# First inputs of the last LSTM formed in its preparation, and the tables loaded in two parts

## The chip, the cores and the metric

The kernel runs on one core of a Trainium2 chip. Its time is the device time of one execution, in microseconds (us). The engines are TensorE (PE, with PEld for its weight loads), VectorE (DVE), ScalarE (ACT), GpSimd (POOL) and SyncE (SP), which issues the DMAs. Each runs its own list of instructions in order, and they meet at semaphores.

## The reference, cut to what matters

The input x is 64 batches of 128 x 128 in fp32. Four layers follow one another, each after a layer norm and each added to x: a graph network with small LSTMs over windows, a layer of eight experts of which two count, a graph network in the eigenvectors of a Laplacian, and a last LSTM over all 128 time steps. The change touches the last one and the first load of all.

```python
def _L1_ffn_ref(x, U_i, V_i, b_i, U_f, V_f, b_f, U_c, V_c, b_c, U_o, V_o, b_o):
    xt = jnp.swapaxes(x, 0, 1)
    xi = xt @ U_i + b_i          # likewise xg with U_c, xo with U_o
    ...
    def step(carry, xs):
        h, c = carry
        i_t = jax.nn.sigmoid(xi_t + h @ V_i)
        g_t = jnp.tanh(xg_t + h @ V_c)
        o_t = jax.nn.sigmoid(xo_t + h @ V_o)
        c_new = h * c + i_t * g_t
        h_new = o_t * jnp.tanh(c_new)
        return ((h_new, c_new), h_new)
```

The f gate isn't used. A step needs the output of the step before it.

## The kernel before

**The start.** The first block holds only SP: it loads `adj` and the constant tables `tab` (128 rows of 2,757 columns; the first 256 are the identity, padded with zeros, the next ones small masks) and waits for both. The block's end is a barrier for all engines. The next block scales the adjacency matrix (`L181` to `L225`), the one after it reduces it to a tridiagonal matrix in 126 steps (`L241` to `L357`); there SP issues the loads of x, of the weights and of the small parameters (`load_others`). In both blocks TensorE also multiplies the identity with the tables' first 512 columns (`L183`, `L249`), into a bank that nobody reads. The other columns are first read when the bisection is set up (`L401` and on).

**The last LSTM's preparation** (`last_lstm`, first block). x is normalized with `scale` and `shift`, transposed, and kept as `XN[d, t, b]`. There are 16 groups of 4 batches, taken in 4 rounds of `STREAMS` = 4 groups. In a round VectorE writes the four buffers `xh` (`L1730`), 16 instructions; TensorE transposes each group into a PSUM bank (`L1711`); ScalarE copies each bank to `XN` (`L1720`). VectorE begins a round when all transposes of the round before are done. After the rounds VectorE scales the three gates' `U3`, `V3` and `b3` (the c gate by 2, since tanh is formed from a sigmoid). SP stores x to DRAM (`aside`) and loads it back as `RES`, with the time steps along the partitions.

**The LSTM's steps** (second block). PSUM's banks 0 to 2 and 3 to 5 are two halves (`gates`), each with the three gates' sums for `AHEAD` = 8 steps of 64 batches. A sum is the input product U·x (`L1772`), plus the bias as a product of one row with `ones_row` (`L1776`), plus the recurrent product V·h (`L1801`). Ahead of the first step TensorE forms the first half's inputs, 12 pieces of 256 columns (`PIECES`), six with `U3` and six with `b3`. In each step it then makes the three recurrent products of 64 columns, one or two pieces for the other half, and a product of the identity with part of `XN` (`L1808`) that nobody reads, 384 columns wide in the first six steps and 256 afterwards. ScalarE takes the sigmoids (`L1830`, `L1832`) and the tanh (`L1834`), VectorE the rest (`L1857` to `L1869`). Every fp32 product is two matmul instructions in the profile, a transpose is one. A turn is 16 steps: the first is written out, the other seven are a loop.

VectorE opens this block with five memsets (`L1839` to `L1843`); `prep` lets TensorE begin the inputs, `h_ready` the steps.

Of the kernel before, what the change touches and what calls it, by code (L numbers as in the profile page):

```python
# [20 lines left out]
N = 128  # L21
# [13 lines left out]
GROUP = 4  # L35
# [1637 lines left out]
def last_lstm(nc, ctx, psum, bank, X, scale, shift, prm, ident, aside, out):  # L1673
# [5 lines left out]
    with ExitStack() as own:  # L1679
# [2 lines left out]
        XN = sb("XN", [N, N + AHEAD, B])  # L1682
        RES = sb("RES", [N, N // 2, DIM])
        U3, V3, b3 = sb("U3", [N, 3 * N]), sb("V3", [N, 3 * N]), sb("b3", [1, 3 * N])
        x_stored, first_back, others_back = sem("stored"), sem("fback"), sem("oback")
        FIRST = AHEAD
        with ExitStack() as inner:
            isb = lambda n, shape: inner.enter_context(nc.sbuf_tensor("lstm_" + n, shape, F32))
# [3 lines left out]
            with nc.Block() as block:  # L1692
                @block.sync
                def _(sp):
                    sp.dma_start(aside, X[:]).then_inc(x_stored, 16)
                    sp.wait_ge(x_stored, 16)
                    back = aside.rearrange("(q s) b d -> s b q d", s=2)
                    for q, done in ((slice(0, FIRST), first_back), (slice(FIRST, N // 2), others_back)):
                        for s in range(2):
                            sp.dma_start(RES[s * B:(s + 1) * B, q, :], back[s][:, q, :]).then_inc(done, 16)  # L1700

                @block.tensor
                def _(pe):
                    pe.sem_inc(xt_ready, 1)
                    with pe.Fori(0, GROUPS // STREAMS) as i:
                        for j in range(STREAMS):
                            pe.wait_ge(xh_ready, i * STREAMS + j + 1)
                            pe.wait_ge(xn_kept, i * STREAMS + 1)
                            for b in range(GROUP):
                                at = slice(b * N, (b + 1) * N)  # L1710
                                mm = T.transpose(bank[j][:, at], xh[j][:, at], ident)  # L1711
                            mm.then_inc(xt_ready, 1)

                @block.scalar
                def _(a):
                    a.sem_inc(xn_kept, 1)
                    with a.Fori(0, GROUPS // STREAMS) as i:
                        for j in range(STREAMS):
                            a.wait_ge(xt_ready, i * STREAMS + j + 2)
                            S.activation(flip(XN, i * STREAMS + j), bank[j][:, :].rearrange("d (b t) -> d b t", t=N),  # L1720
                                         ACT.Copy).then_inc(xn_kept, 1)

                @block.vector
                def _(v):
                    with v.Fori(0, GROUPS // STREAMS) as i:
                        for j in range(STREAMS):
                            v.wait_ge(xt_ready, i * STREAMS + 1)
                            for b in range(GROUP):
                                n = (i * STREAMS + j) * GROUP + b
                                op = V.tensor_scalar(xh[j][:, b * N:(b + 1) * N],  # L1730
                                                X[:, bass.ds(n, 1), :].rearrange("p a d -> p (a d)"),
                                                scale[:, bass.ds(n, 1)], shift[:, bass.ds(n, 1)],
                                                ALU.mult, ALU.add)
                            op.then_inc(xh_ready, 1)
                    for k, gate in enumerate("ico"):
                        f = 2.0 if gate == "c" else 1.0
                        w = slice(k * N, (k + 1) * N)
                        V.tensor_scalar(U3[:, w], prm["U_" + gate], f, None, ALU.mult)
                        V.tensor_scalar(V3[:, w], prm["V_" + gate], f, None, ALU.mult)
                        V.tensor_scalar(b3[:, w], prm["b_" + gate], f, None, ALU.mult)  # L1740

        STEPS = 2 * AHEAD
        PAIRS = STEPS // 2
# [1 line left out]
        state = sb("state", [N, STEPS, B])  # L1745
        sig = [sb(f"sig{j}", [N, 3, B]) for j in range(2)]
        t1, u, cell, tcell = (sb(n, [N, B]) for n in ("t1", "u", "cell", "tcell"))
        ones_row = sb("ones_row", [1, GW])

        gates, rows = [psum[:, 0:3, :], psum[:, 3:6, :]], bank[6:8]  # L1750
        (prep, z_ready, o_ready, sig_ready, sigo_ready, t1_ready, u_ready, c_ready, tc_ready, h_ready,
# [9 lines left out]
        with nc.Block() as block:  # L1761
            @block.tensor
            def _(pe):
# [21 lines left out]
                def to_rows(pair, k):  # L1785
# [1 line left out]
                    T.transpose(rows[k % 2][:, 0:N], state[:, 2 * (k % PAIRS):2 * (k % PAIRS) + 2, :].rearrange("d a b -> d (a b)"),  # L1787
                                ident)\
                        .then_inc(rows_ready, 1)

                for k, part, side in PIECES:
                    inputs(0, 0, k, part, side)

                def turn(i, first):
                    for j in range(STEPS):
# [41 lines left out]
            def _(v):  # L1837

                V.memset(cell[:], 0.0)  # L1839
                V.memset(t1[:], 0.0).then_inc(t1_ready, 1)  # L1840
                V.memset(ones_row[:], 1.0)  # L1841
                V.memset(XN[:, N:N + AHEAD, :], 0.0).then_inc(prep, 1)  # L1842
                V.memset(state[:, STEPS - 1, :], 0.0).then_inc(h_ready, 1)  # L1843

# [82 lines left out]
def build(nc, ins, out):  # L1927
    ctx = ExitStack()
    with ctx:
# [35 lines left out]
        with nc.Block() as block:  # L1965
            @block.sync
            def _(sp):
                sp.dma_start(adj[:], ins["adj"]).then_inc(loaded, 16)
                sp.dma_start(tab[:], ins["tables"]).then_inc(loaded, 16)
                sp.wait_ge(loaded, 32)  # L1970

        def load_others(sp):
            for k in range(4):
# [4 lines left out]
            for n in small:  # L1978
                source = ins[n].partition_broadcast(N) if n in SPREAD else ins[n]
                sp.dma_start(p[n][:], source).then_inc(small_loaded, 16)  # L1980

        prm = {"Wr": p["Wr"][:], "br": p["L0_ffn_br"][:], "gamma": p["L0_ffn_gamma"][:], "beta": p["L0_ffn_beta"][:],
               "iota8": tb("iota8"), "b2rep": p["b2rep"][:], "W1": p["W1"], "W2": p["W2"], "b1": p["b1"]}
# [84 lines left out]
```

## Time and profile before

| | us |
|---|---|
| median of 3 runs | 1923.24 (1922.48 to 1924.72) |
| the profiled execution's own time | 1930.45 |
| its span, first to last instruction | 1928.7 |
| PE busy | 1698.1 (88%) |
| DVE busy | 1296.7 (67%) |
| ACT busy | 932.6 (48%) |
| POOL busy | 280.2 (15%) |
| first instruction of VectorE | 7.38 |
| the LSTM's preparation, from VectorE's first instruction to the next block's first | 1586.07 to 1609.67 |
| first recurrent product | 1624.78 |

The profiled execution is one of its own, some 7 us longer than the median. All places below are counted from its first instruction. The granted clock is the share of its full speed of 2.4 GHz that TensorE was given: 1.00, or 0.50 for 1.2 GHz.

### The profile page before, as it was taken

The numbers are of one execution on the slowest core, as the hardware profiler recorded it, in microseconds if no ns is written. First come the engines' busy times: TensorE is split into PE (matmuls) and PEld (weight loads), VectorE is DVE, ScalarE is ACT, GpSimd is POOL, SyncE is SP. The second block draws the span as 40 slices with busy tenths as digits, with TensorE's granted clock in tenths as the row PEclk, the third lists the DMA queues.
The fourth block names the chain that finished last, engine by engine and source line by source line (L and its number), as shares of the span: only waits on it lengthen the run. The fifth ranks groups of instructions, "written<-read, shape, count | busy, mean of one in ns | idle before, by whom it ended". The sixth has DMA issues, their size and how long they took to land. (4 is left out here: it accounts for less than half of the span.)

```text
span 1928.7 us, 28159 instructions
## 1 busy us (share of the span) xinstructions
PE 1698.1 (88%) x7147; PEld 1045.3 (54%) x7147; DVE 1296.7 (67%) x5406; ACT 932.6 (48%) x2523; POOL 280.2 (15%) x652
## 2 busy tenths in 40 slices
PE   7999999986557787899866999999999778999998
PEld 3444666642222343222363777777776555666666
DVE  5777665679878878798567898884146463444444
ACT  3884665666323333323222666666666643333332
POOL 1222222210000000000020333333333100000000
PEclk9999997898778888899957999999999886999999
DMA  6000000000000000000100000000000016000000
GB/s 180 1 1 1 2 2 1 1 1 0 0 0 0 1 1 1 0 1 0 44 0 1 1 0 0 0 0 0 0 0 1 1 44 131 12 11 14 19 11 22
DMA packets 22959, 24.43 MB, mean 13 GB/s; under 512 B 1861, under 2 KB 20041, under 8 KB 22089
## 3 DMA queue, kind: packets, MB, share of 16 engines
q1 hardware_dynamic: 22856, 23.34, 4.6%
q8 instruction: 31, 0.51, 0.1%
q14 instruction: 72, 0.58, 0.1%
HBM read 14.95 MB, written 8.39 MB: 12 GB/s over the span
## 5 line engine op out<-in xcount | busy, mean ns | idle before, releaser
L1343 PE MATMUL psum<-wide,Wih 128*128 128x512 f32 (+1 forms) x504 | 325.1, 762 | 90.8 <-DVE win_o L1399 55.0
L1618 PEld LDWEIGHTS psum<-Whh,hT 128*128 128x128 f32 x2048 | 248.4, 192 | 61.7 <-issue 55.8
L1618 PE MATMUL psum<-Whh,hT 128*128 128x128 f32 x2048 | 249.3, 275 | 0.0
L1601 PE MATMUL psum<-wide,Wih 128*128 (+1 forms) x516 | 242.7, 593 | 1.1 <-PEq L1525 1.1
L1343 PEld LDWEIGHTS psum<-wide,Wih 128*128 128x128 f32 x504 | 104.0, 211 | 221.4 <-issue 102.1
L1649 ACT ACTIVATE scaled<-psum,weight 128x128 f32<-128x128 f32 x512 | 145.9, 369 | 125.9 <-PE psum L1618 125.9
L249 PE MATMUL psum<-tab 128*128 128x512 f32 x320 | 181.5, 654 | 0.0
L1670 POOL TENSOR_TENSOR total<-total,scaled 128x512 f32<-128x512 f32 x112 | 142.6, 1273 | 244.6 <-ACT scaled L1649 244.6
L1635 ACT ACTIVATE hT<-psum,b 128x512 f32<-128x512 f32 x258 | 167.5, 697 | 6.8 <-PE psum L1601 5.8
L1346 PE MATMUL psum<-win_o,Whh 128*128 128x512 f32 (+1 forms) x288 | 137.9, 562 | 0.0
L1346 PEld LDWEIGHTS psum<-win_o,Whh 128*128 128x128 f32 x288 | 61.0, 212 | 117.3 <-issue 117.3
L1601 PEld LDWEIGHTS psum<-wide,Wih 128*128 128x128 f32 x516 | 88.5, 191 | 64.1 <-issue 64.0
L1801 PEld LDWEIGHTS psum<-lstm_state,lstm_V 128*128 128x128 f32 x768 | 100.7, 194 | 39.8 <-DVE lstm_state L1867 33.5
L1801 PE MATMUL psum<-lstm_state,lstm_V 128*128 128x64 f32 x768 | 108.6, 278 | 10.1 <-DVE lstm_state L1867 10.1
L1830 ACT ACTIVATE lstm_sig<-psum 128x128 f32<-128x128 f32 x128 | 35.5, 277 | 154.4 <-PE psum L1801 154.3
L1377 ACT ACTIVATE win_i<-win_c 128x512 f32<-128x512 f32 (+1 forms) x72 | 41.8, 583 | 131.5 <-DVE win_c L1413 101.7
L1857 DVE SCALAR_TENSOR_TENSOR lstm_u<-lstm_sig 128x64 f32<-128x64 f32 x128 | 28.8, 225 | 110.8 <-ACT lstm_sig L1830 110.8
L513 DVE TENSOR_TENSOR prod<-P,coef 128x128 f32<-128x128 f32 x320 | 92.7, 290 | 8.7
L1491 POOL COPY wide<-moe_xsel 128x512 f32 x16 | 10.1, 632 | 594.4 <-ACT moe_xsel L1482 594.4
L1002 DVE BATCH_NORM_STATS2 stats<-x 128x6 f32<-128x128 f32 x192 | 39.4, 278 | 75.5 <-ACT x L1654 75.3
L277 ACT ACTIVATE coef<-coef 128x1 f32<-128x1 f32 x126 | 48.7, 387 | 82.8 <-DVE P L324 82.7
L266 PEld LDWEIGHTS psum<-P,coef 128*128 128x128 f32 x250 | 47.6, 200 | 75.8 <-ACT coef L280 42.4
(540 smaller groups left out, 3077.7 us busy)
## 6 DMA issues: line engine op xcount, KB each, us to landing
aside<-x SPq DMA_DIRECT2D x1, 4096.0 KB, 11.8
out<-lstm_RES SPq DMA_DIRECT2D x16, 256.0 KB, 3.4
lstm_RES<-aside SPq DMA_DIRECT2D x2, 1792.0 KB, 18.7
tab<-in_tables SPq DMA_DIRECT2D x1, 1378.5 KB, 5.7
Wih<-in_Wih SPq DMA_DIRECT2D x1, 1024.0 KB, 5.1
Whh<-in_Whh SPq DMA_DIRECT2D x1, 1024.0 KB, 7.2
Wih<-in_W SPq DMA_DIRECT2D x1, 1024.0 KB, 5.9
Whh<-in_W SPq DMA_DIRECT2D x1, 1024.0 KB, 8.0
```

The costliest lines, as they stand in the source:

```text
L249: T.matmul(bank[3][:, 0:columns], ident, tab[:, 0:columns], start=True, stop=True)
L266: T.matmul(nxt, col(YC).to_broadcast([N, N]), Q_[:, t + 2:N], start=True, stop=False)\
L277: S.activation(col(NORM), head(t), ACT.Sqrt, bias=col(REST), scale=head(t)).then_inc(s["norm_ready"], 1)
L513: c(V.tensor_tensor(prod[:], P[:, seg, j:j + 2, :], coef[:, k, :, :, :].rearrange("p a l s -> p a (l s)"), ALU.mult))
L1343: mm = T.matmul(bank[4 * j + gate][:, 0:cols], wih[:, w], at(p, batches, count, i * 2 + j, s), start=True, stop=s == 0)
L1346: mm = T.matmul(bank[4 * j + gate][:, 0:cols], whh[:, w], act[j][O][:, 0:cols], start=False, stop=True)
L1601: T.matmul(bank[2 * (n % 2) + c][:, :], prm["W1"][:, e * HIDDEN + c * N:e * HIDDEN + (c + 1) * N], xnT[:, bass.ds(g, 1), :].rearrange("p a ...
L1618: mm = T.matmul(bank[4 + e % 2][:, at], hT[e % 2][c][:, at], prm["W2"][:, w:w + DIM], start=c == 0, stop=c == 1)
L1635: S.activation(hT[n % 2][c][:], bank[2 * (n % 2) + c][:, :], ACT.Gelu, bias=prm["b1"][:, e * 2 + c:e * 2 + c + 1]).then_inc(gelu_ready, 1)
L1649: op = S.activation(scaled[e % 2][:, at], bank[4 + e % 2][:, at], ACT.Copy, scale=weight[:, bass.ds(g * GROUP + b, 1), e:e + 1] .rearrange ...
L1670: G.tensor_tensor(total[:], total[:], scaled[e % 2][:], ALU.add).then_inc(added, 1)
L1801: mm = T.matmul(gates[half][:, k, place * B:(place + 1) * B], V3[:, w], state[:, (j - 1) % STEPS, :], start=False, stop=True, skip_group_c ...
```

## The change

Two things are changed.

In the LSTM's preparation, the bias of the first eight steps is put into banks 0 to 2 by three products of 512 columns (with `start=True`), ahead of the first transposes. The transposes go to banks 3 to 6 (`EARLY`). After each later round, and after the last eviction, TensorE adds the input products of the round before: for each gate one product over 8 steps x 16 batches = 128 columns. `U3` and `b3` are formed for this by ScalarE at the block's start, `ones_row` by VectorE. TensorE's loop over the rounds is written out. Bank j is written again when its own eviction is over. The 12 pieces ahead of the first step are gone from the second block, and so is its memset of `ones_row`.

At the start, `tab` is loaded in two parts: the first 512 columns (`GW`) in the first block, the rest at the end of `load_others`, with a wait of SP for it.

```diff
+        ones_row = sb("ones_row", [1, GW])
+        EARLY = range(3, 3 + STREAMS)
...
                 def _(pe):
                     pe.sem_inc(xt_ready, 1)
-                    with pe.Fori(0, GROUPS // STREAMS) as i:
+                    PART = STREAMS * GROUP
+
+                    def first_inputs(part):
+
+                        for k in range(3):
+                            batches = slice(part * PART, (part + 1) * PART)
+                            T.matmul(psum[:, k, :].rearrange("d (a b) -> d a b", b=B)[:, :, batches],
+                                     U3[:, k * N:(k + 1) * N], XN[:, 0:AHEAD, batches],
+                                     start=False, stop=False, skip_group_check=True)
+
+                    pe.wait_ge(ones_set, 1)
+                    pe.wait_ge(doubled, 1)
+                    for k in range(3):
+                        T.matmul(psum[:, k, :], b3[:, k * N:(k + 1) * N], ones_row[:], start=True, stop=False,
+                                 skip_group_check=True)
+                    for i in range(GROUPS // STREAMS):
                         for j in range(STREAMS):
                             pe.wait_ge(xh_ready, i * STREAMS + j + 1)
-                            pe.wait_ge(xn_kept, i * STREAMS + 1)
+                            if i:
+                                pe.wait_ge(xn_kept, (i - 1) * STREAMS + j + 1)
                             for b in range(GROUP):
                                 at = slice(b * N, (b + 1) * N)
-                                mm = T.transpose(bank[j][:, at], xh[j][:, at], ident)
+                                mm = T.transpose(bank[EARLY[j]][:, at], xh[j][:, at], ident)
                             mm.then_inc(xt_ready, 1)
+                        if i:
+                            first_inputs(i - 1)
+                    pe.wait_ge(xn_kept, GROUPS)
+                    first_inputs(GROUPS // STREAMS - 1)
...
                 def _(a):
-                    a.sem_inc(xn_kept, 1)
+                    for k, gate in enumerate("ico"):
+                        f = 2.0 if gate == "c" else 1.0
+                        w = slice(k * N, (k + 1) * N)
+                        S.activation(b3[:, w], prm["b_" + gate], ACT.Copy, scale=f)
+                        op = S.activation(U3[:, w], prm["U_" + gate], ACT.Copy, scale=f)
+                    op.then_inc(doubled, 1)
...
                 def _(v):
+                    V.memset(ones_row[:], 1.0).then_inc(ones_set, 1)
...
-                        V.tensor_scalar(U3[:, w], prm["U_" + gate], f, None, ALU.mult)
                         V.tensor_scalar(V3[:, w], prm["V_" + gate], f, None, ALU.mult)
-                        V.tensor_scalar(b3[:, w], prm["b_" + gate], f, None, ALU.mult)
...
-                for k, part, side in PIECES:
-                    inputs(0, 0, k, part, side)
...
-                V.memset(ones_row[:], 1.0)
...
                 sp.dma_start(adj[:], ins["adj"]).then_inc(loaded, 16)
-                sp.dma_start(tab[:], ins["tables"]).then_inc(loaded, 16)
+                sp.dma_start(tab[:, 0:GW], ins["tables"][:, 0:GW]).then_inc(loaded, 16)
                 sp.wait_ge(loaded, 32)
...
+            sp.dma_start(tab[:, GW:], ins["tables"][:, GW:]).then_inc(tables_loaded, 16)
+            sp.wait_ge(tables_loaded, 16)
```

## Rows read from the trace of the kernel before

**Rows 1.** The page's chain that ended last, by line.

```profile
PE psum L1801 5%; PE psum L1776 3%; PE psum L1808 3%; PE psum L1772 2%; ACT lstm_sig L1830 0%; ACT lstm_tcell L1834 0%; DVE lstm_cell L1861 0%; DVE lstm_u L1857 0%; DVE lstm_state L1867 0%; PE psum L1787 0%; DVEq L1866 0%; DVEq L1860 0%; DVE lstm_XN L1842 0%; DVE lstm_ones_row L1841 0%; DVE lstm_RES L1849 0%
```

**Rows 2.** SP's waits, 0 to 60 us: total us, times, longest.

```profile
SPq L1965 <- DMA tab<-in_tables: 5.3, 1, 5.3
```

**Rows 3.** DMA issues: count, KB each, median us to landing.

```profile
lstm_RES<-aside SPq DMA_DIRECT2D x2, 256.0 KB, 4.1
tab<-in_tables SPq DMA_DIRECT2D x1, 1378.5 KB, 5.7
...
adj<-in_adj SPq DMA_DIRECT2D x1, 64.0 KB, 1.9
```

**Rows 4.** Timeline of the first 30 us: start us, duration us, what, [idle before].

```profile
7.38 0.17 DVE L195 MEMSET ones<- 128x128 f32 x1 [7.38 <-PEq L1965]
...
18.31 0.34 PEld L249 LDWEIGHTS psum<-tab 128*128 128x128 f32 x1 [0.52 <-issue]
...
19.17 0.34 PEld L249 LDWEIGHTS psum<-tab 128*128 128x128 f32 x1 [0.52 <-issue]
```

**Rows 5.** Timeline of the LSTM's preparation.

```profile
1585.57 0.33 SPq L1695 DMA_DIRECT2D aside<-x  x1
1586.07 4.20 DVE L1730 TENSOR_SCALAR lstm_xh<-x,scale,shift 128x128 f32 x16 [1.00 <-PEq L1704]
1587.25 0.72 PEld L1711 LDWEIGHTS psum<-tab,lstm_xh 128*128 128x128 f32 x4 [11.59 <-DVE lstm_xh L1730]
1588.50 4.12 ACT L1720 ACTIVATE lstm_XN<-psum 128x512 f32 x4 [5.89 <-PE psum L1711]
1591.70 4.19 DVE L1730 TENSOR_SCALAR lstm_xh<-x,scale,shift 128x128 f32 x16 [1.43 <-PE psum L1711]
1605.37 3.94 ACT L1720 ACTIVATE lstm_XN<-psum 128x512 f32 x4 [1.51 <-PE psum L1711]
1608.14 0.21 DVE L1740 TENSOR_SCALAR lstm_b<-L_ffn_b_o 1x128 f32<-1x128 f32 x1
```

**Rows 6.** Timeline from the second block's start to step 0.

```profile
1609.67 0.11 DVE L1839 MEMSET lstm_cell<- 128x64 f32 x1 [1.32 <-PEq L1692]
1609.72 1.28 ACT L1830 ACT_TABLE_LOAD   x1 [0.41 <-PEq L1692]
1609.90 0.48 DVE L1841 MEMSET lstm_ones_row<- 1x512 f32 x1
1610.44 0.48 DVE L1842 MEMSET lstm_XN<- 128x512 f32 x1
1610.98 1.22 PE L1772 MATMUL psum<-lstm_XN,lstm_U 128*128 128x256 f32 x2 [3.07 <-DVE lstm_XN L1842]
1624.78 1.54 PE L1801 MATMUL psum<-lstm_state,lstm_V 128*128 128x64 f32 x6
1625.93 0.28 ACT L1830 ACTIVATE lstm_sig<-psum 128x128 f32<-128x128 f32 x1 [14.93 <-PE psum L1801]
```

**Rows 7.** Timeline of SP's issues, 30 to 60 us: the last.

```profile
43.03 1.50 SPq L1980 DMA_DIRECT2D b2rep<-in_b2rep  x1
```

**Rows 8.** One line's instructions: ns min/median/max, first and last start.

```profile
L401 DVE TENSOR_TENSOR P<-eabs,tab x3: 285/291/293, 415.2 to 425.1; 128x128 f32<-128x128 f32 x3
```

**Rows 9.** Busy time by stretches of 2 us; PEclk is the granted clock.

```profile
18.00:20.00 2.00, 2.00 (x3) 0.67 (x2) 1.32 (x9) 0.39 (x1) 0.90 (x4) 0.50 0.53 134
...
1594.00:1596.00 2.00, 2.00 (x9) 1.39 (x9) 1.89 (x8) 1.88 (x2) 0.00 (x0) 0.50 0.62 266
...
1598.00:1600.00 2.00, 1.14 (x8) 0.84 (x8) 2.00 (x9) 0.94 (x2) 0.00 (x0) 1.00 0.39 118
...
1620.00:1622.00 2.00, 2.00 (x5) 1.00 (x4) 0.00 (x0) 0.00 (x0) 0.00 (x0) 0.50 1.03 153
```

**Rows 10.** The chain in order of time: start us, us, what.

```profile
1636.55 0.61 PE psum L1801 x6
...
1673.77 0.61 PE psum L1801 x6
```

More of the change, by code:

```diff
@@ L1684, in last_lstm @@
         U3, V3, b3 = sb("U3", [N, 3 * N]), sb("V3", [N, 3 * N]), sb("b3", [1, 3 * N])
-        x_stored, first_back, others_back = sem("stored"), sem("fback"), sem("oback")
+        ones_row = sb("ones_row", [1, GW])
+        x_stored, first_back, others_back, ones_set, doubled = (
+            sem("stored"), sem("fback"), sem("oback"), sem("ones"), sem("doubled"))
+        EARLY = range(3, 3 + STREAMS)
         FIRST = AHEAD
@@ L1719, in _ @@
                             a.wait_ge(xt_ready, i * STREAMS + j + 2)
-                            S.activation(flip(XN, i * STREAMS + j), bank[j][:, :].rearrange("d (b t) -> d b t", t=N),
+                            S.activation(flip(XN, i * STREAMS + j),
+                                         bank[EARLY[j]][:, :].rearrange("d (b t) -> d b t", t=N),
                                          ACT.Copy).then_inc(xn_kept, 1)
@@ L1747, in last_lstm @@
         t1, u, cell, tcell = (sb(n, [N, B]) for n in ("t1", "u", "cell", "tcell"))
-        ones_row = sb("ones_row", [1, GW])
         gates, rows = [psum[:, 0:3, :], psum[:, 3:6, :]], bank[6:8]
@@ L1968, in _ @@
                 sp.dma_start(adj[:], ins["adj"]).then_inc(loaded, 16)
-                sp.dma_start(tab[:], ins["tables"]).then_inc(loaded, 16)
+                sp.dma_start(tab[:, 0:GW], ins["tables"][:, 0:GW]).then_inc(loaded, 16)
                 sp.wait_ge(loaded, 32)
+        tables_loaded = sem("tables_loaded")
         def load_others(sp):
```

## The prediction

> **What bounds the kernel now.** The page comes first, for the chain that ended last: the last LSTM holds most of it, with its recurrent products (L1801), the input products (L1772), the bias products (L1776) and the filler products (L1808) [rows 1]. Two stretches feel the change: the start, where nothing but SP works, and the LSTM's preparation with the beginning of its steps. For the start I read SP's waits, the DMA issues and the timeline [rows 2 to 4]. SP waits 5.3 us for the tables; adj has long landed; VectorE's first instruction stands at 7.38 us and everything later hangs on it. So the table load is on the path, byte for byte. For the LSTM I read the timeline of both blocks [rows 5, 6]. The preparation runs in four rounds. VectorE normalizes 16 batches in 4.2 us and waits 1.43 us until TensorE has transposed the last of them (xh has one buffer for each group of a round), so a round is 5.63 us (1586.07 to 1591.70) and VectorE and TensorE set it in turn. ScalarE's evictions run beside and end at 1605.37 + 3.94 = 1609.31, 1 us after VectorE's last scaling (1608.14 + 0.21). The next block starts at 1609.67; TensorE then forms the first eight steps' inputs alone from 1610.98 to 1624.78, while the other engines wait.
>
> **The start.** The change loads 512 of the tables' columns first: 128 x 512 x 4 B = 256 KB in place of 1378.5 KB. From issue to landing adj's 64 KB took 1.9 us and the whole table 5.7 us [rows 3]. A straight line between the two gives 1.9 + 192 x (3.8 / 1314.5) = 2.5 us for 256 KB; the one 256 KB read there is, of lstm_RES in pieces of 512 B beside larger transfers, took 4.1 us. I take 3.0, nearer to the line, since here too the queue is empty. Gain 2.7 us, between 1.6 (4.1 us) and 3.8 (1.9 us). The other 1122 KB move into the next block, behind 25 issues on SP's queue, the last of them at 43.03 us [rows 7]; with 5.7 us for the whole table they land near 50 us, and the first reader of those columns is L401 at 415.2 us [rows 8]. SP's new wait has nothing behind it but the block's end, which comes after 400 us. The x load is issued earlier by the same 2.7 us. Price nothing; if that cover were gone, 5.7 us at most.
>
> **Taken out of the LSTM block.** Before, 15.11 us pass from the block's first instruction (1609.67) to the first recurrent product (1624.78) [rows 6]. The 24 matmuls (2 for each product, 0.575 us apart) go. The ones_row memset, 0.54 us until the next one begins, moves to the preparation. What stays ahead of step 0 is four memsets: 1.33 us less 0.54 = 0.79, and a semaphore, 0.85 in all. ScalarE's table load (1.28 us from the start) then ends at 1.33 and the first sigmoid comes 1.15 after step 0's products begin (1624.78 to 1625.93), at 2.0: still covered. Removed: 14.26 us.
>
> **Put ahead of round 0.** ScalarE forms U3 and b3 in six copies before it is needed for evictions. The nearest row is its 128 x 128 activation of 0.28 us [rows 6]; with a little between them 0.3 each, 1.8 in all, from 1585.57 (SP's issue marks the block's start [rows 5]) to 1587.4. The ones_row memset is done by 1586.1, earlier. Then TensorE makes three bias products of 512 columns, six matmuls, and all transposes stand behind them on its queue. At the low clock that the granted clock shows here (0.50, 1.2 GHz) [rows 9], 512-column matmuls of L249, also at 0.50, begin 0.85 us apart (18.31, 19.17) [rows 4, 9]; 6 x 0.85 = 5.1 us. Half of that, 2.6, would be the high level; twice the 256-column interval, 6 x 1.15 = 6.9, is the upper bound. I take 5.1, the same column count. TensorE is free at 1592.5. By then VectorE's four groups (ready by 1590.8) are waiting and the 16 transposes go back to back. A group of four has its weight loads in 0.72 us and frees ScalarE 1.25 us after it begins [rows 5]; I take 0.93 for a group, 3.7 for the round (2.9 to 5.0), and 0.2 until VectorE goes on. It restarts at 1596.4 instead of 1591.70: 4.7 us late, with bounds from adding the ends, 2 to 7.5. Nothing absorbs this, since VectorE can't write xh before all four groups are transposed, and a later round is as long as it was.
>
> **Between the rounds.** Products of part 0, 1 and 2 are six matmuls of 128 columns each, behind a round's transposes. At 0.93 / 4 = 0.23 us they take 1.4 us. From VectorE's restart to TensorE's next transpose there are 1.2 us (1586.07 to 1587.25), so the first group begins 0.2 late and the others catch up, because a group takes TensorE 0.93 and VectorE 1.05. Price nothing; without that cover 0.2 to 1 us a round, inside the bounds below. The new wait on xn_kept is for an eviction of the round before: long done.
>
> **At the end.** The last products need the last eviction. TensorE ends its transposes near 1608.2 in the old times, part 2 takes it to 1609.6, so it is TensorE and not the eviction (1609.31) that comes last by 0.3; part 3 adds 1.4. The block ends 1.7 us later than by the eviction alone. Bounds: 0.7 (products at the high clock, queue free) to 3.0 (strided reads in runs of 16 elements cost double; no row shows them). The six VectorE scalings that leave (0.14 us apart) were behind the eviction's cover and give nothing.
>
> **Sum.** LSTM: 14.26 - 4.7 - 1.7 = 7.9 us (ends 3.8 and 11.6). With the start's 2.7 (1.6 to 3.8) it is 10.6 us. The profiled execution took 1930.45 us for a span of 1928.7, which is 7.2 above the median of 1923.24. On its own time the sum gives 1919.9; the work that changes is the same in every execution, so I take the 10.6 from the median: 1912.6 us.
>
> **The clock.** This is the open part. It was 0.50 while TensorE transposed in round 1, 1.00 in a part of round 2, and 0.50 again from about 1611 to 1634, although TensorE was busy all the time (2.00 of 2.00 us in 1620 to 1622) [rows 9]. Half the matmuls of that stretch are bias products with one active row. Only after three steps of recurrent, input and filler products did it rise. Those three steps lasted 1624.78 to 1636.55, 11.8 us, where three at the high level are 7.0 (the next 16 steps take 37.22 us, from 1636.55 to 1673.77, 2.33 each [rows 10]): 4.8 us, also paid before. I take it as paid again.
> The Trainium skill, "TensorE: Matmul & The Clock Gate" (Part 1, what is actually happening), says the gate is throttled by default and sustained activity releases it. Taken plainly it would release the clock during the 5.1 us of bias products. By it the sum would be 10.6 + about 1.7 there + 4.8 in the steps = 17.1 us. The stretch of 1611 to 1624 speaks against the plain form, in this trace.
>
> **Rivals.**
> A, clock high when the steps begin. For it: the preparation now holds 16 transposes and six products in each 5.63 us in place of 16 transposes, and the trace shows a rise during such rounds. Against: at the high level the same work fills half the time, and the rise of round 2 was lost again by 1611; about 1.2 us of idle still lie between blocks. It gives back the 4.8 and 0.7 of the last products: 10.6 + 5.5 = 16.1, 1907.1 us. The Trainium skill's rule quoted above leads to this side too.
> B, the additions weigh more: bias at 6.9, the transposes at 5.0 a round, doubled last products, tables landing in 4.1 us. All of it together leaves 10.6 - 1.8 - 1.3 - 1.3 - 1.1 = 5.1 us, most of it about 6: 1917 us. Against it is that each takes its far end.
> C, the change does little: the product work only moves. That holds if rounds 1 to 3 are lengthened by the full 1.4 us and the bias is at its far end: 10.6 - 4.2 - 1.8 - 1.3 = 3.3, within 0.2%. Against is the 1.43 us VectorE wait that now covers the products.
> D, slower: the 13.8 us of TensorE work ahead of step 0 is gone, and the clock stays low deeper into the steps. A low step costs 11.8 / 3 - 2.33 = 1.6 us more. Seven more low steps cancel the gain, nine make the kernel slower by 0.2%. The filler is 384 columns wide only in the first six steps, so a rise missed there could be missed for long; the whole first turn (13 more steps) costs 21 us: 1933 us. Against: the old stretch rose at the third step after work that itself had not raised it.
>
> **How the numbers follow.** What a measurement of this kernel can tell from no change is about 0.2%, 3.8 us. Chances: forecast 0.60 (own range 1909 to 1916), A 0.20, B 0.10, C 0.05, D 0.05. Faster: forecast, A and B, less a little of B's tail, 0.88. Within 0.2%: 0.07. Slower: 0.05. The range leaves out C, D and the far ends of A and B: 1907 to 1918.
>
> **What the new profile would show.** VectorE's first instruction near 4.7 us; six matmuls of b3 from 1587.4 (less 2.7) for about 5 us with one active row; VectorE's second round some 4.7 us later than the old distance, 10.3 us after the first in place of 5.6; the later rounds at 5.6; six products behind each; step 0's first recurrent product 0.85 us after its block's first instruction and about 8 us nearer to the preparation's start (31 us in place of 38.7); a low granted clock for two to four steps. The prediction falls if the clock differs at the steps' beginning, if the bias products take far from 5.1 us, or if the later rounds lengthen.

## The result and the profile after

| | us |
|---|---|
| before, median of 8 runs | 1921.65 (1915.48 to 1924.72) |
| changed, median of 8 runs | 1905.22 (1901.67 to 1912.49) |
| ratio of the changed to the kernel before | 0.9922, 95% interval 0.9905 to 0.9940 |
| the changed kernel's profiled execution, own time and span | 1904.22 and 1902.4 |

The kernel became faster by 0.6 to 0.95%, which is 11.5 to 18.3 us. The forecast was 10.6 us and 1912.6, and the time lies 1.8 us below its range of 1907 to 1918.

First the start and the tables. Timeline of the changed kernel's first microseconds (start us, us, what, idle before), then its DMA issues (count, KB each, median us to landing), then the first reader of the late columns (ns min/median/max, first and last start):

```profile
1.18 0.42 SPq L1992 DMA_DIRECT2D tab<-in_tables  x1
...
4.46 0.17 DVE L195 MEMSET ones<- 128x128 f32 x1 [4.46 <-PEq L1988]
```

```profile
tab<-in_tables SPq DMA_DIRECT2D x1, 1122.5 KB, 6.4
...
tab<-in_tables SPq DMA_DIRECT2D x1, 256.0 KB, 2.8
```

```profile
L401 DVE TENSOR_TENSOR P<-eabs,tab x3: 286/293/293, 401.7 to 411.6; 128x128 f32<-128x128 f32 x3
```

The 256 KB land 2.8 us after their issue, and VectorE begins at 4.46 in place of 7.38 [rows 4]: 2.92 us earlier. The rest, issued at 40.35, lands 6.4 us later, 355 us before L401 reads it.

The preparation of the LSTM, in order of time:

```profile
1571.43 0.33 SPq L1698 DMA_DIRECT2D aside<-x  x1
...
1572.02 4.15 DVE L1760 TENSOR_SCALAR lstm_xh<-x,scale,shift 128x128 f32 x16
...
1572.91 5.45 PE L1721 MATMUL psum<-lstm_ones_row,lstm_b 1*128 1x512 f32 x6 [10.55 <-ACT lstm_U L1743]
...
1578.29 3.67 PE L1730 MATMUL psum<-tab,lstm_xh 128*128 128x128 f32 x16
...
1582.23 4.19 DVE L1760 TENSOR_SCALAR lstm_xh<-x,scale,shift 128x128 f32 x16 [6.06 <-PE psum L1730]
...
1587.38 1.49 PE L1714 MATMUL psum<-lstm_XN,lstm_U 128*128 128x128 f32 x6
1587.85 4.20 DVE L1760 TENSOR_SCALAR lstm_xh<-x,scale,shift 128x128 f32 x16 [1.43 <-PE psum L1730]
...
1592.59 0.83 PE L1714 MATMUL psum<-lstm_XN,lstm_U 128*128 128x128 f32 x6
1593.02 4.19 DVE L1760 TENSOR_SCALAR lstm_xh<-x,scale,shift 128x128 f32 x16 [0.97 <-PE psum L1730]
```

The six bias matmuls take the time from 1572.91 to the first transpose at 1578.29, the 16 transposes follow back to back in 3.67 us, and VectorE waits 6.06 us in place of 1.43 [rows 5]. The six product matmuls behind a round (L1714) take 1.49 us at the low clock and 0.83 at the high one, and VectorE's next round doesn't wait for them. Its last wait is even shorter than before, 0.97 us, because the clock was high.

Then the border of the two blocks and step 0:

```profile
1598.17 2.56 PE L1714 MATMUL psum<-lstm_XN,lstm_U 128*128 128x128 f32 x12
1598.51 1.03 ACT L1748 ACTIVATE lstm_XN<-psum 128x512 f32 x1 [0.29 <-PE psum L1730]
...
1601.08 0.11 DVE L1863 MEMSET lstm_cell<- 128x64 f32 x1 [3.46 <-PEq L1695]
...
1602.02 0.85 PE L1825 MATMUL psum<-lstm_state,lstm_V 128*128 128x64 f32 x6 [1.30 <-DVE lstm_state L1866]
...
1609.41 0.78 PE L1825 MATMUL psum<-lstm_state,lstm_V 128*128 128x64 f32 x6
```

The last eviction ends at 1599.54, the next block begins 1.54 us later (0.36 before [rows 5, 6]), and step 0 begins 0.94 us after that. Three steps, from 1602.02 to 1609.41, take 7.39 us. Before, from 1624.78 to 1636.39 on the same measure, they took 11.61. Here is the granted clock (the last figure but two) in stretches of the changed kernel, from its fourth round into its first steps:

```profile
1593.00:1596.00 3.00, 1.74 (x12) 1.07 (x11) 2.98 (x12) 1.96 (x2) 0.00 (x0) 1.00 1.18 177
...
1597.00:1600.00 3.00, 2.77 (x13) 2.51 (x13) 0.61 (x4) 2.25 (x3) 0.00 (x0) 0.50 1.18 188
1600.00:1602.00 2.00, 0.73 (x6) 0.54 (x6) 0.74 (x4) 0.88 (x1) 0.00 (x0) 0.99 1.18 177
1602.00:1604.00 2.00, 1.98 (x11) 1.34 (x11) 0.45 (x2) 1.11 (x4) 0.00 (x0) 1.00 1.17 175
...
1606.00:1608.00 2.00, 1.78 (x10) 1.04 (x8) 0.77 (x4) 0.70 (x3) 0.00 (x0) 1.00 0.71 107
```

The kernel before, from its fourth round to the third step:

```profile
1606.00:1608.00 2.00, 1.92 (x10) 1.19 (x8) 2.00 (x12) 2.00 (x3) 0.00 (x0) 0.66 1.18 175
1608.00:1610.00 2.00, 0.00 (x0) 0.00 (x0) 0.64 (x6) 1.59 (x3) 0.00 (x0) 1.00 1.18 177
1610.00:1612.00 2.00, 1.02 (x2) 0.50 (x2) 0.95 (x3) 1.00 (x1) 0.00 (x0) 0.69 1.18 176
...
1632.00:1634.00 2.00, 2.00 (x8) 1.39 (x6) 0.45 (x2) 0.00 (x0) 0.00 (x0) 0.50 0.00 0
1634.00:1636.00 2.00, 2.00 (x8) 1.43 (x8) 0.90 (x4) 0.76 (x3) 0.00 (x0) 0.83 0.00 0
```

Both kernels lose a high clock near the border of the blocks. Before, it rose in the fourth round, fell again while TensorE stood idle for 3.07 us ahead of the input pieces [rows 6], and stayed at 0.50 through the pieces and into the third step. In the changed kernel it was lost within the fourth round, and rose once more at 1600.0, among the last 12 product matmuls; TensorE's idle time ahead of step 0 was 1.30 us, and it stayed high.

Put together, in us from the preparation's first DMA issue (1585.57 before, 1571.43 after):

| | before | after |
|---|---|---|
| second round of VectorE | 6.13 | 10.80 |
| fourth round of VectorE | 17.38 | 21.59 |
| last eviction's end | 23.74 | 28.11 |
| next block's first instruction | 24.10 | 29.65 |
| step 0 | 39.21 | 30.59 |
| from step 0, three steps | 11.61 | 7.39 |
| from step 0 to the span's end | 303.9 | 300.4 |

So the start gives 2.9, the stretch to step 0 8.6 and the stretch behind it 3.5: 15.0 us. The two spans differ by 26.3; the other 11.2 us lie between VectorE's first instruction and the preparation, where both kernels have the same instructions, but for the late part of the tables, which is loaded there. Busy times over that shared stretch's first 393 us, the kernel before and then the changed one:

```profile
7.00:400.00 393.00, 379.25 (x1543) 229.43 (x1543) 273.69 (x1761) 252.50 (x881) 103.90 (x493) 0.92 0.07 20
```

```profile
7.00:400.00 393.00, 376.75 (x1580) 226.09 (x1579) 278.66 (x1797) 259.62 (x896) 106.97 (x504) 0.96 0.08 22
```

The granted clock was 0.92 there in one and 0.96 in the other. Most of this is a matter of the single execution, as the experiments show.

### The profile page after: what moved, and what is told of

Its sections match the earlier page's. It is cut to its first block and busy times, and to the rows that moved or that the text cites. A ratio compares the mean times of both kernels' runs of the same rounds, so it can differ in the third digit from the quotient of the medians.

```text
span 1902.4 us, 28145 instructions
## 1 busy us (share of the span) xinstructions
PE 1674.6 (88%) x7153; PEld 1032.9 (54%) x7153; DVE 1295.7 (68%) x5400; ACT 935.1 (49%) x2529; POOL 281.3 (15%) x652
## 5 line engine op out<-in xcount | busy, mean ns | idle before, releaser
L249 PE MATMUL psum<-tab 128*128 128x512 f32 x320 | 177.0, 639 | 0.0
L1825 PEld LDWEIGHTS psum<-lstm_state,lstm_V 128*128 128x128 f32 x768 | 98.6, 191 | 41.3 <-DVE lstm_state L1890 34.9
L1825 PE MATMUL psum<-lstm_state,lstm_V 128*128 128x64 f32 x768 | 106.8, 275 | 12.4 <-DVE lstm_state L1890 10.3
## 6 DMA issues: line engine op xcount, KB each, us to landing
aside<-x SPq DMA_DIRECT2D x1, 4096.0 KB, 11.3
```

The costliest lines, as they stand in the source:

```text
L249: T.matmul(bank[3][:, 0:columns], ident, tab[:, 0:columns], start=True, stop=True)
L1825: mm = T.matmul(gates[half][:, k, place * B:(place + 1) * B], V3[:, w], state[:, (j - 1) % STEPS, :], start=False, stop=True, skip_group_c ...
```

## The experiments

All eleven were timed beside the kernel before, e1 to e4 on one chip, e5 to e8 on a second, e9 to e11 on a third. The first four columns of figures come from one profiled execution each: step 0 in us from the preparation's first DMA issue, the first three steps, step 0 to the span's end, and the sum of the first and the third of these. The median is of the timed runs, and the ratio is to the kernel before on the same chip, with its 95% interval. The expectations follow it, each behind its edit.

| kernel | step 0 | three steps | to the end | sum | median | ratio |
|---|---|---|---|---|---|---|
| before | 39.21 | 11.61 | 303.9 | 343.1 | 1921.65 | |
| changed | 30.59 | 7.39 | 300.4 | 331.0 | 1905.22 | 0.9922 (0.9905 to 0.9940) |
| e1_tables | 39.21 | 11.61 | 303.7 | 342.9 | 1915.48 | 0.9982 (0.9966 to 0.9999) |
| e2_lstm | 30.58 | 7.38 | 300.4 | 331.0 | 1909.82 | 0.9956 (0.9941 to 0.9970) |
| e3_bias_early | 25.27 | 10.16 | 302.2 | 327.5 | 1899.73 | 0.9901 (0.9887 to 0.9916) |
| e4_all_rows | 34.43 | 7.31 | 299.2 | 333.6 | 1912.60 | 0.9979 (0.9962 to 0.9996) |
| e5_products_last | 34.46 | 7.39 | 300.3 | 334.8 | 1908.56 | 0.9934 (0.9909 to 0.9959) |
| e6_all_rows_after | 29.28 | 7.38 | 299.1 | 328.4 | 1901.89 | 0.9906 (0.9872 to 0.9940) |
| e7_early_and_filler | 25.31 | 7.38 | 299.4 | 324.7 | 1900.01 | 0.9895 (0.9868 to 0.9923) |
| e8_changed_again | 30.60 | 10.20 | 303.1 | 333.7 | 1908.19 | 0.9932 (0.9905 to 0.9959) |
| e9_rows_early_filler | 25.24 | 7.39 | 299.5 | 324.7 | 1900.92 | 0.9896 (0.9866 to 0.9927) |
| e10_one_filler | 30.50 | 7.39 | 300.3 | 330.8 | 1902.55 | 0.9921 (0.9892 to 0.9950) |
| e11_before_again | 39.21 | 11.61 | 303.9 | 343.1 | 1918.73 | 0.9993 (0.9971 to 1.0015) |

**One half at a time.** e1 is the kernel before with this edit alone:

```diff
-                sp.dma_start(tab[:], ins["tables"]).then_inc(loaded, 16)
+                sp.dma_start(tab[:, 0:GW], ins["tables"][:, 0:GW]).then_inc(loaded, 16)
...
+            sp.dma_start(tab[:, GW:], ins["tables"][:, GW:]).then_inc(tables_loaded, 16)
+            sp.wait_ge(tables_loaded, 16)
```

> The kernel before with the tables loaded in two parts, and nothing else of the change. If the change's two halves add up, VectorE's first instruction comes at 4.4 to 4.6 us in place of 7.38 and the time falls by 2.9 us (ratio 0.9985), the later columns landing long before their first use. If the second part of the tables disturbed the reduction that follows, the gain would be less than 2 us. The LSTM's three first steps stay at the low clock, near 11.8 us, or whatever the kernel before has. What the measured 16 us beyond 2.9 are must then come from the LSTM.

VectorE's first instruction stood at 4.46 us again, and the ratio is worth 0.2 to 6.5 us around 3.5. The LSTM is that of before, to 0.2 us. e2 has the rest of the change, with the tables in one piece (the edit of e1 taken back from the changed kernel).

> The changed kernel with the tables loaded in one piece, as before. Theory A (the clock is given back): step 0 comes 30.6 us after the preparation's first DMA issue (39.2 before), and the first three steps take near 7.4 us in place of 11.8 because the preparation's last rounds leave the clock high; together 12 to 13 us, ratio 0.993 to 0.994. Theory B (the high clock of the profiled execution was chance): three steps near 11 to 12 us in this profile and a gain of 8 to 9 us, ratio 0.9955.

The profile is theory A's: step 0 at 30.58, three steps in 7.38. The ratio, 5.8 to 11.3 us, is nearer to theory B's 8 to 9. The next run shows why both can be.

**The changed kernel again**, without an edit, for a second profile.

> The changed kernel once more, to be compared on one chip with the three others. Theory A, that the clock is high at step 0 by the kernel's own work: the same pattern again, high from 28.6 us after the preparation's start on, three steps in 7.4 us. Theory B, that it was chance: another place of the rise, three steps anywhere from 7.4 to 12 us. The start to the preparation may differ by some 10 us from the profiled execution of before, as it did between the two kernels that share all code there.

Neither theory as it was put. The preparation repeats to 0.02 us and the clock rises again 28.6 us after its start, but here it fell again 1.4 us after step 0 began, while TensorE was busy without a break:

```profile
1600.00:1602.00 2.00, 1.69 (x9) 1.28 (x8) 0.00 (x0) 0.48 (x1) 0.00 (x0) 0.74 1.17 176
1602.00:1604.00 2.00, 1.01 (x8) 0.97 (x8) 0.75 (x4) 1.63 (x3) 0.00 (x0) 1.00 1.18 176
1604.00:1606.00 2.00, 2.00 (x5) 0.86 (x4) 0.90 (x4) 0.35 (x2) 0.00 (x0) 0.61 1.17 176
1606.00:1608.00 2.00, 2.00 (x9) 1.63 (x8) 0.00 (x0) 0.28 (x1) 0.00 (x0) 0.50 1.18 179
```

Step 0 began at 1602.99 here. Three steps took 10.20 us, and step 0 to the end 303.1. So behind the start of step 0 the same code gains 3.5 us in one execution and 0.8 in another. With the other parts, 2.9 + 8.6, the change is worth 12.3 or 15.0 us, and the ratio of this run, 0.9932 (7.9 to 18.2 us), and the first one's 15.0 both hold this.

**The kernel before again**, without an edit.

> The kernel before, profiled a second time. From the preparation's first DMA issue to step 0 the same 39.2 us, and three steps in 11.6 us, if these are of its own work. The stretch from VectorE's first instruction to the preparation was 1578.2 us in the first profile and 1562.8 to 1575.2 in the eight others, which share its code: if that is chance of each execution, it comes near 1568 here; if the change or its parts shorten it, it comes near 1578 again.

The LSTM repeats: 39.21, 11.61. The shared stretch took 1577.3 us, as in the first profile (1578.2). By what I had expected that speaks for the change or its parts. But in e2, whose code is that of before up to the preparation, it took 1569.6, and in e4, also with the tables in one piece, 1562.8; in e5, with the tables split, 1575.2. It goes with the granted clock of its first 400 us: in the three slowest of the thirteen profiles (1575.2 to 1578.2 us) that was 0.92, in the ten others (1562.8 to 1572.9) 0.94 to 0.97. That of e11:

```profile
7.00:400.00 393.00, 379.26 (x1543) 228.66 (x1544) 273.83 (x1762) 252.30 (x882) 104.17 (x494) 0.92 0.07 20
```

The profiled executions of before (1930.45 and 1929.59) stand at the slow end of its runs, whose medians were 1918.7 to 1921.7. If all else of e11's median execution was as in the profiled one, its stretch was 10.9 us shorter, an estimate of 1566.4 us, within the range of the others. So a short stretch doesn't need the change, as e2 and e4 show; that the change has no part of a few us in it is not shown, and what makes an execution take one course or the other is open.

**What keeps the clock low.** In the kernel before, the six bias pieces ahead of step 0 were given 128 active rows, with the same columns and sum:

```diff
+                V.memset(b_all[:], 0.0).then_inc(b_set, 1)
+                V.memset(ones_all[:], 1.0)
+                v.wait_ge(b_set, 1)
+                V.tensor_scalar(b_all[0:1, :], b3[:], 1.0, None, ALU.mult).then_inc(b_set, 1)
...
                 for k, part, side in PIECES:
-                    inputs(0, 0, k, part, side)
+                    if part:
+                        T.matmul(gates[0][:, k, side * HW:(side + 1) * HW], b_all[:, k * N:(k + 1) * N],
+                                 ones_all[:], start=False, stop=False, skip_group_check=True)
+                    else:
+                        inputs(0, 0, k, part, side)
```

> The kernel before, with the six bias products ahead of step 0 made over 128 active rows (row 0 the bias, the others zero) in place of one; the same columns and the same sum, at 0.4 to 1.2 us more of VectorE work ahead. If products with one active row are what left the clock at 0.50 through the 13.8 us of input products, the clock rises within them: they take 8 to 11 us and the first three steps 7 to 8 in place of 11.8, together 7 us less, ratio 0.996. If the rows are nothing to the clock and it was the idle ahead of them or the small matmuls, the 13.8 and 11.8 us stay and the kernel is 0.5 to 1 us slower.

Its timeline, and two stretches with the granted clock:

```profile
1600.64 1.06 PE L1773 MATMUL psum<-lstm_XN,lstm_U 128*128 128x256 f32 x2
1601.50 1.01 PE L1794 MATMUL psum<-lstm_ones_all,lstm_b_all 128*128 128x256 f32 x2
1602.35 0.60 PE L1773 MATMUL psum<-lstm_XN,lstm_U 128*128 128x256 f32 x2
...
1604.94 0.78 PE L1806 MATMUL psum<-lstm_state,lstm_V 128*128 128x64 f32 x6
```

```profile
1600.00:1602.00 2.00, 2.00 (x6) 1.55 (x6) 0.00 (x0) 0.00 (x0) 0.00 (x0) 0.50 1.18 176
1602.00:1604.00 2.00, 2.00 (x10) 1.73 (x9) 0.00 (x0) 0.00 (x0) 0.00 (x0) 0.92 1.17 175
```

The clock rose 5 us into the products, they took 1597.07 to 1604.94, 7.9 us in place of 13.8, and three steps took 7.31. Also at the low clock a pair of matmuls came each 0.86 us and not each 1.15 as before [rows 6: 24 matmuls, 0.575 us apart]; changing between one row and 128 has a cost of its own here. So e4 doesn't tell the one row from the wider spacing that came with it. It is one profile, and its clock had already taken another course where its code is still that of before: it stayed at 0.50 through the fourth round and up to the pieces. The sum of the profile is 9.5 us better than before. The timed ratio says 0.8 to 7.3 us, less than that, with runs from 1906 to 1920; whether other executions have another course of the clock can't be seen from them.

The same with the changed kernel's three bias products, formed before the transposes. Here the spacing is equal, 0.85 to 0.86 us for a matmul of 512 columns with one row or with 128, so that the rows alone differ, and a later start:

```diff
-                        T.matmul(psum[:, k, :], b3[:, k * N:(k + 1) * N], ones_row[:], start=True, stop=False,
+                        T.matmul(psum[:, k, :], b_all[:, k * N:(k + 1) * N], ones_all[:], start=True, stop=False,
                                  skip_group_check=True)
```

> The changed kernel with the three bias products over 128 active rows (row 0 the bias, the rest zero) in place of one. If active rows are what counts for the clock, it rises within or just behind the 5.4 us of bias products, the first 16 transposes take 2.5 us in place of 3.7, and VectorE restarts about 1 us earlier in spite of 0.5 us more of memsets and copies ahead. If they don't count, the clock stays at 0.50 until round 2 and VectorE restarts 0.5 us later than the changed kernel's 10.8 us after the start. Steps as in the changed kernel.

```profile
1573.59 5.13 PE L1722 MATMUL psum<-lstm_ones_all,lstm_b_all 128*128 128x512 f32 x6 [12.56 <-ACT lstm_U L1747]
1578.56 1.91 PE L1731 MATMUL psum<-tab,lstm_xh 128*128 128x128 f32 x16
```

The clock rose with the last bias matmuls and stayed at 1.00 to the last 3 us of the span. The 16 transposes took 1.91 us in place of 3.67. VectorE restarted 10.63 us after the start, only 0.17 earlier than in the changed kernel where 1 was expected, because the bias matmuls had begun 2.0 us later behind the extra memsets and copies (0.5 expected). Step 0 came 1.3 us earlier, and the kernel was 6.3 us below e8 by the medians of the same chip (5.3 by the sums, of which 2.8 are e8's three slow steps); the intervals of the two ratios overlap. The changed kernel's clock stood at 0.50 through the 5.4 us of one-row products and on to 18.4 us after the start in all four profiles that have this code there (the changed kernel, e2, e8, e10), here it rose 8.1 us after the start. e4 and e6 point the same way, each with one profile.

**The bias products off the path.** They were moved to the end of the spectral block, their operands formed beside the third norm:

```diff
                         T.matmul(bank[2 * j + 1][:, :], UT, s3[j][:], start=True, stop=True).then_inc(p4_ready, 1)
+                pe.wait_ge(out_ready, (ROUNDS - 1) * STREAMS + 1)
+                bias_products()
...
-                    pe.wait_ge(ones_set, 1)
-                    pe.wait_ge(doubled, 1)
-                    for k in range(3):
-                        T.matmul(psum[:, k, :], b3[:, k * N:(k + 1) * N], ones_row[:], start=True, stop=False,
-                                 skip_group_check=True)
```

> The changed kernel with the three bias products of 512 columns made at the end of the spectral block, where TensorE has nothing left to do while VectorE takes the last moments; their operands are formed beside the third layer norm. If the bias products are on the preparation's path as the forecast has it, the first round's transposes begin 1.2 us after VectorE's first instruction again, and the preparation is 4.2 to 4.7 us shorter than in the changed kernel: ratio 0.989 to 0.991 to the kernel before. If VectorE's restart was bound by something else, it stays within 1 us of the changed kernel (0.992). The spectral block's end should not move, since its moments end 4 us after TensorE's last product.

```profile
1562.14 2.84 PE L2063 MATMUL psum<-lstm_ones_row,lstm_b 1*128 1x512 f32 x6
...
1596.54 0.85 PE L1818 MATMUL psum<-lstm_state,lstm_V 128*128 128x64 f32 x6 [1.30 <-DVE lstm_state L1859]
...
1598.02 1.21 PE L1796 MATMUL psum<-lstm_ones_row,lstm_b 1*128 1x256 f32 x2
1599.17 1.65 PE L1825 MATMUL psum<-lstm_XN,tab 128*128 128x384 f32 x2
```

At the high clock that TensorE still had there, they take 2.84 us, and VectorE's second round begins 6.14 us after the start again: the 4.7 us were theirs. Step 0 came 5.3 us earlier than in the changed kernel. But the clock, high through the last rounds, fell 1 us after step 0 began (the filler of L1825 took 1.65 us for what took 0.91 at the high clock), and three steps took 10.16 us. Two fillers were added to e3, one ahead of the last eviction's products, the other as the first instruction of the next block:

```diff
+                    T.matmul(bank[7][:, :], ident, X[:, 0:GROUP, :].rearrange("p b d -> p (b d)"),
+                             start=True, stop=True, skip_group_check=True)
                     pe.wait_ge(xn_kept, GROUPS)
...
+                T.matmul(bank[7][:, :], ident, X[:, 0:GROUP, :].rearrange("p b d -> p (b d)"),
+                         start=True, stop=True, skip_group_check=True)
                 pe.wait_ge(prep, 1)
```

> The kernel with the early bias products, which saved 5.3 us of preparation and gave 1.8 us back because the clock fell just as step 0 began (three steps 10.2 us in place of 7.4). Two filler products of 512 columns are added where TensorE waits: ahead of the last eviction and ahead of step 0. If the fall came from TensorE's idle time around the block's border, the clock stays at 1.00, the three steps take 7.4 us and the kernel is 2 to 3 us faster than without the fillers, ratio 0.989 to the kernel before. If the fillers delay the products they stand ahead of, step 0 comes up to 1 us later, and the gain is 1 us or less.

```profile
1594.30 1.02 PE L1734 MATMUL psum<-x,tab 128*128 128x512 f32 x2
1595.16 0.83 PE L1719 MATMUL psum<-lstm_XN,lstm_U 128*128 128x128 f32 x6
1596.29 1.10 PE L1786 MATMUL psum<-x,tab 128*128 128x512 f32 x2 [0.30 <-PEq L1700]
1597.29 0.85 PE L1822 MATMUL psum<-lstm_state,lstm_V 128*128 128x64 f32 x6
```

Step 0 came at 25.31, no later than without them, the clock stayed at 1.00, and three steps took 7.38: 2.8 us better than e3 by the sum. By the runs e3 and e7 can't be told apart (0.9901 and 0.9895). Against e8 on the same chip e7 is 8.2 us faster by the medians and 9.0 by the sums, though the intervals of their ratios overlap slightly. Two further versions: the second filler alone in the changed kernel (e10), and e7 with its early bias products over 128 rows (e9).

> The changed kernel with one filler product of 512 columns ahead of step 0, while TensorE waits for the memsets. The changed kernel's clock stayed high in one profiled execution and fell 1.4 us after step 0 began in another (three steps 7.4 and 10.2 us). If the idle time around the block's border decides this, the filler keeps it high: three steps 7.4 us, 300 us from step 0 to the end, and a median at or up to 2.7 us below the changed kernel's. If the filler runs over the memsets, step 0 comes up to 0.9 us later than the 30.6 us.

> The kernel with the early bias products and two fillers, its early bias products over 128 active rows. They lie under VectorE's last moments in any case. If they only move the clock's fall to a later point, the preparation is unchanged or up to 0.5 us shorter a round, ratio 0.987 to 0.990 to the kernel before; if the extra work beside the layer norm is on its path, up to 1 us slower than with one row (0.9895).

In e10 the clock stayed high and nothing was delayed (30.50); its ratio, 0.9921, isn't clear of e8's 0.9932. One profile can't tell whether the filler did it, since the same code without it kept the clock in two of three (the changed kernel and e2, not e8). e9 is e7 over again by the time, the sums are both 324.7, but its clock is a third sign of what one row does: ahead of the preparation, where TensorE idles, the clock fell 1.8 and 2.1 us after the end of the one-row products in e3 and e7, and 5.2 us after the end of those over 128 rows in e9.

**What hiding the products is worth.** In e5 all 24 product matmuls stand behind the last eviction:

```diff
-                        if i:
-                            first_inputs(i - 1)
                     pe.wait_ge(xn_kept, GROUPS)
-                    first_inputs(GROUPS // STREAMS - 1)
+                    for part in range(GROUPS // STREAMS):
+                        first_inputs(part)
```

> The changed kernel with the 24 matmuls of the first input products all behind the last eviction, none between the rounds. What hiding them is worth: 18 more matmuls at 0.14 to 0.23 us each stand ahead of step 0, so it comes 2.5 to 4.5 us later than the changed kernel's 30.6 us after the preparation's start. For the clock: if it is the products between the rounds that raised it (rise 18.4 us after the start, in round 2), it now rises later or falls again, the rounds cost the 0.46 us more again that they cost before, and the first three steps may be slow (9 to 12 us in place of 7.4). If the back-to-back transposes behind the bias products raised it, the pattern stays. Time 3 to 8 us above the changed kernel.

They took 4.58 us there, and step 0 came 3.9 us later than in the changed kernel. The clock rose only as the fourth round began (21.8 us after the start, 18.4 in the changed kernel), fell, and rose once more just ahead of the second block, so that the steps had it high: three in 7.39. The loss of 3.9 was thus made up by 2.8 against e8, and the medians, 1908.56 and 1908.19, don't differ; 3 to 8 us had been expected. The products between the rounds bring the first rise forward. A high clock in the steps doesn't need them: here it came from a rise among the 24 products that stand behind the last eviction.

## Why the prediction missed, by its own steps

**The start** was right: 2.92 us for a forecast of 2.7, the 256 KB landing in 2.8 us where 3.0 was taken. The late columns and SP's wait cost nothing, as forecast.

**Taken out of the LSTM block** was right: from the block's first instruction to step 0 0.94 us (0.85), so 14.17 us removed (14.26).

**Put ahead of round 0** was right: the bias matmuls 5.4 us with a start 0.3 us earlier than taken, transposes 3.67 (3.7), VectorE's restart 4.67 us late (4.7). e3 confirms it from the other side.

**Between the rounds** cost nothing, as forecast. The high clock in the third round gave 0.45 back (VectorE's wait 0.97 in place of 1.43).

**At the end** it was 1.18 us (1.7), with part of the products at the high clock. The last eviction ended 28.11 - 23.74 = 4.37 later, so the **sum** for the LSTM is 14.17 - 4.37 - 1.18 = 8.62, for a forecast of 7.9.

**The clock** is the step that failed: "I take it as paid again". The 4.8 us of three low steps (4.2 by the starts of their first matmuls) were given back whole in the first profiled execution and to 1.4 us in the second. To the span's end that was 3.5 and 0.8 us. That is net of 1.0 us that the loop behind the first turn lost in both. Rival A had the outcome and not the mechanism: it named the denser rounds, but the clock that these raised at 18.4 us was lost again in the fourth. What step 0 met was the rise at 28.6 us, among the last 12 product matmuls, where TensorE has work without a break and then only 1.30 us of idle time. The counterargument to A misread the trace: it held that the rise of round 2 was lost by 1611, but that one was lost near 1601, and a second one, in the fourth round, fell at 1610.8, at the end of 3.07 us without work for TensorE. And what came behind the border then were pieces of which half had one row; in e4, without those, the clock rises within the pieces, and the three slow steps are gone. How much of the high clock at step 0 is due to the products just ahead of it, to the shorter idle time and to the missing one-row pieces is not separated. The chance of 0.20 for A was too small; the three profiles of the unedited LSTM code (the changed kernel, e2 and e8) have two of A's kind and one between. The term itself was sized a little high: three steps at the high clock took 7.39 us, not 7.0.

**The Trainium skill's rule** ("TensorE: Matmul & The Clock Gate", Part 1, what is actually happening: sustained activity releases the gate) fits products over 128 rows, in e4 and e6. It doesn't fit those with one row: before, TensorE was busy without a break from 1611 to 1624 at 0.50, half of it with one row, and in the changed kernel the 5.4 us of one-row products did not release the clock either.

**The base.** I subtracted from 1923.24, the median of three runs; with eight it was 1921.65, and 1918.7 to 1920.9 in later sets. The profile's parts give 12.3 to 15.0 us, which from 1921.65 is 1906.7 to 1909.4. So of the 7.4 us between forecast and result the base has 1.6, the terms to step 0 0.9, the stretch behind it, with the clock, 0.8 to 3.5; the remaining 1.4 to 4.1 are within the ratio's interval, and nothing here tells their cause.

## What to carry to other kernels

When work is taken off the path ahead of a chain of small dependent matmuls, ask what the clock is when the chain begins, and price it both ways as a part of the likeliest case and not as a side case: here it was worth up to a quarter of the gain. Products with one active row kept TensorE busy here while its clock stayed at 0.50 (13.8 us with full ones between, 5.4 us alone). Put them where TensorE has nothing else to do, or over all rows. Move a product that stands ahead of everybody's first work (here 4.7 us) into the idle end of an earlier block.

## What the hardware showed that I had not expected

The course of the clock mostly repeats in place: in the kernel before, in e1 and in e11 the preparation, step 0 and three steps agree to 0.01 us, in their three profiled executions. In the changed kernel's two profiles it repeats as far as step 0 and parts there. It need not: e4, with the same preparation as before, had no rise in the fourth round.

The loop's turns of 16 steps took 36.63 us in the kernel before and in e7, and 37.02 to 36.77 in the changed kernel, 1.1 us over seven turns, all of it in the eighth step of a turn (2.49 and 2.26 us in place of 2.13). The steps' code is the same. The slow eighth step is in e2, e5, e8 and e10 too, and not in e1, e3, e4, e6, e7, e9 and e11: it goes with the code ahead of the steps and not with the single execution, nor with the clock at step 0, since e8 has it as well. The cause is open. It is why three steps gained 4.2 us, the first turn 4.6, and the stretch to the end only 3.5.
